# The first stage's attention denominators in f16 halves, with the residual in three buffers

## The edit

In `phase_direct` the denominators' factors, q (held in RF, f32) and the per-head sums of k (DF, f32), are each split into two f16 halves, and three f16 products take the place of one f32 product, as `phase_out` has it already. ScalarE writes the high half of a chunk of q (RH), GpSimd the low half; the low half lies in the tiles TV that hold transposed v in another part of the image. Parts of the splitting of the next image's x (chunks 4 to 7) move into the first steps of the attention. The residual tile XR has three buffers and its loads are issued earlier. One constant tile (gavg) goes away, its factor is applied on VectorE.

```diff
-        XR = [sb(f"XR{i}", [128, 2, CHUNK], f32) for i in range(2)]
+        XR = [sb(f"XR{i}", [128, 2, CHUNK], f32) for i in range(3)]
+        RH = [sb(f"RH{i}", [128, 2, CHUNK], f16) for i in range(2)]
+        def RL(n, t, at=0, u=4):
+            return view(TV[t], (n % 2 == 0) * 520 + at * 130, (130, u), (1, 128))
+        DM = sb("DM", [128, 2, 2, 16], f16)
...
# SyncE
                     if i % 2 and s >= 2:
                         store_o(b, s - 2)
-                    if i % 2 and s < NCH:
+                    if i % 2 == 0 and 3 <= s < NCH:
                         load_xr(b, s)
...
                     for T in range(3, 6):
+                        if T == 5:
+                            for n in range(3):
+                                load_xr(b, n)
                         store_grid(b, T)
...
# GpSimd
+                def direct_q_low(b, n):
+                    pool.wait_ge(den_full.sem, den_full.at(b, n - 2))
+                    for t in range(2):
+                        pool.wait_ge(rs_high.sem, rs_high.at(b, 2 * n + t))
+                        pool.tensor_tensor(RL(n, t), view(RF, t * NPIX + n * CHUNK, (128, 4), (1, 128)),
+                                           view(RH[n % 2], t * CHUNK, (128, 4), (1, 128)), ALU.subtract)\
+                            .then_inc(rs_low.sem, 1)
...
                 def attend(b, i):
                     n = i // 2 - 1
+                    if i % 2 == 0 and 2 <= i // 2 + 1 < NCH:
+                        direct_q_low(b, i // 2 + 1)
...
                         for i in range(ATTEND):
                             attend(b - 1, i)
-                    if more:
-                        for n in range(NCH):
-                            split_x(b + 1, n)
+                            for n in range(INSIDE, NCH):
+                                if i == (0, 1, 3, 5)[n - INSIDE]:
+                                    split_x(b, n, high=n < EARLY)
+                    for t in range(2):
+                        if more:
+                            for n in range(INSIDE // 2):
+                                split_x(b + 1, t * INSIDE // 2 + n)
+                        direct_q_low(b, t)
...
# ScalarE
+                def direct_q_high(b, n):
+                    act.wait_ge(den_full.sem, den_full.at(b, n - 2))
+                    act.wait_ge(q_relu.sem, q_relu.at(b, NCH + n))
+                    for t in range(2):
+                        act.activation(RH[n % 2][:, t, :], RF[:, t, cols(n)], ACT.Copy).then_inc(rs_high.sem, 1)
...
+                    if i % 2 and 2 <= s + 2 < NCH:
+                        direct_q_high(b, s + 2)
...
+                        if attends and i in (1, 3):
+                            x_high_late(b, EARLY + i // 2)
...
# VectorE
+                        if attends and i in (2, 4):
+                            x_low(b, EARLY + i // 2 - 1, 0)
...
# TensorE
                     for p4 in range(4):
                         for t in range(2):
                             c = (p4 * 2 + t) * 16
-                            ins = nc.tensor.matmul(ps(("den", n))[:, c:c + 16],
-                                                   view(RF, t * NPIX + n * CHUNK + p4 * 128, (1, 128)), DF[:, t, :],
-                                                   start=True, stop=True)
+                            q = RH[n % 2][:, t, p4 * 128:(p4 + 1) * 128], RL(n, t, p4, 1)
+                            ins = matmul_pairs(nc, ps(("den", n))[:, c:c + 16], q, (DM[:, t, 0, :], DM[:, t, 1, :]), True, True)
                     ins.then_inc(den_full.sem, 1)
```

More of the change, by code:

```diff
@@ L95, in normalised_attention_tiles @@
 def normalised_attention_tiles(sb, images):
+    dsum = [sb(f"dsum{i}", [128, 128], f32) for i in range(images)]
+    rden = [sb(f"rden{i}", [128, 128], f32) for i in range(2)]
+    BD, BDT = (dsum[0], rden[1]) if images == 1 else (sb("BD", [128, 128], f32), sb("BDT", [128, 128], f32))
     return dict(
-        dsum=[sb(f"dsum{i}", [128, 128], f32) for i in range(2)],
-        rden=[sb(f"rden{i}", [128, 128], f32) for i in range(2)],
+        dsum=dsum, rden=rden, BD=BD, BDT=BDT,
         rdx=[sb(f"rdx{i}", [128, 8 * 128], f32) for i in range(2)],
@@ L164, in phase_direct @@
         GN_BANK = 3
-        LINKS = 16
+        LINKS = 20
+        EARLY, INSIDE = 6, 4
         wp = sb("wp", [128, 2, 256], f32)
@@ L169, in phase_direct @@
         zero_ready, grids_zeroed, ones = signal("zero_ready", 1), signal("grids_zeroed", 3), signal("ones", 2)
-        const_in, const_done = signal("const_in", 4, 16), signal("const_done", 1)
+        const_in = signal("const_in", 4, 16)
         taps_in, pad_zeroed, pad_chain = signal("taps_in", 2, 16), signal("pad_zeroed", 2), signal("pad_chain", 1)
@@ L177, in phase_direct @@
         xf_done = signal("xf_done", 16)
-        xn_done = [signal(f"xn_done{i}", NCH) for i in range(2)]
+        xn_done = [signal(f"xn_done{i}", n) for i, n in enumerate((NCH, EARLY))]
+        xn_late = signal("xn_late", NCH - EARLY)
         xl_done = [signal(f"xl_done{i}", NCH) for i in range(2)]
@@ L188, in phase_direct @@
         we_full, we_high, we_low = signal("we_full", 2), signal("we_high", 2), signal("we_low", 2)
-        df_ready = signal("df_ready", 2)
+        dm_ready = signal("dm_ready", 2)
+        rs_high, rs_low = signal("rs_high", 16), signal("rs_low", 16)
         den_full, den_read, rd_done, rx_done = (signal(n, NCH) for n in ("den_full", "den_read", "rd_done", "rx_done"))
@@ L192, in phase_direct @@
         qh_done, ql_done, o_full, o_done = (signal(n, 16) for n in ("qh_done", "ql_done", "o_full", "o_done"))
-        xr_in = [signal(f"xr_in{i}", NCH // 2, 16) for i in range(2)]
-        xr_out = [signal(f"xr_out{i}", NCH // 2, 16) for i in range(2)]
+        XR_USES = (3, 3, 2)
+        xr_in = [signal(f"xr_in{i}", n, 16) for i, n in enumerate(XR_USES)]
+        xr_out = [signal(f"xr_out{i}", n, 16) for i, n in enumerate(XR_USES)]
         def place(first, T, n):
@@ L265, in load_xr @@
                 def load_xr(b, n):
-                    sp.wait_ge(xr_out[n % 2].sem, xr_out[n % 2].at(b, n // 2 - 1))
-                    sp.dma_start(XR[n % 2][:], dview(K.xp, b * (C * NPIX) + n * CHUNK,
+                    sp.wait_ge(xr_out[n % 3].sem, xr_out[n % 3].at(b, n // 3 - 1))
+                    sp.dma_start(XR[n % 3][:], dview(K.xp, b * (C * NPIX) + n * CHUNK,
                                                     (NPIX, 128), (128 * NPIX, 2), (1, CHUNK)))\
-                        .then_inc(xr_in[n % 2].sem, 16)
+                        .then_inc(xr_in[n % 3].sem, 16)
                 def store_o(b, n):
@@ L273, in store_o @@
                     sp.dma_start(dview(K.x1a, b * (C * NPIX) + n * CHUNK,
-                                       (NPIX, 128), (128 * NPIX, 2), (1, CHUNK)), XR[n % 2][:])\
-                        .then_inc(xr_out[n % 2].sem, 16)
+                                       (NPIX, 128), (128 * NPIX, 2), (1, CHUNK)), XR[n % 3][:])\
+                        .then_inc(xr_out[n % 3].sem, 16)
                 def store_kernels(t):
@@ L341, in _ @@
                     sp.wait_ge(s.sem, s.at(0, 3 * BLK - 1))
-                for s in xr_out:
-                    sp.wait_ge(s.sem, s.at(NB - 1, NCH // 2 - 1))
+                for s, n in zip(xr_out, XR_USES):
+                    sp.wait_ge(s.sem, s.at(NB - 1, n - 1))
             @block.gpsimd
@@ L416, in attend, with high_done, split_x @@
                                                A["qhl"][n % 2][:, t, 0, :], ALU.subtract).then_inc(ql_done.sem, 1)
[L418 to L423, removed]
+                def high_done(n):
+                    return (xn_done[1], n) if n < EARLY else (xn_late, n - EARLY)
+                def split_x(b, n, high=True, low=True):
+                    done, i = high_done(n)
+                    if high:
+                        pool.wait_ge(xf_done.sem, xf_done.at(b, 2 * n + 1))
+                        pool.wait_ge(p_full.sem, p_full.at(b - 1, 5 * NCH + n))
+                        pool.tensor_tensor(XH[:, 1, cols(n)], X[:, 1, cols(n)], view(zero, 0, (0, CHUNK)), ALU.add)\
+                            .then_inc(done.sem, 1)
                     if low:
-                        pool.wait_ge(xn_done[1].sem, xn_done[1].at(b, n))
+                        pool.wait_ge(done.sem, done.at(b, i))
                         pool.tensor_tensor(XL[:, 1, cols(n)], X[:, 1, cols(n)], XH[:, 1, cols(n)], ALU.subtract)\
@@ L496, in repeat_reciprocals, with x_high_late @@
                                    ACT.Copy).then_inc(rx_done.sem, 1)
+                def direct_q_high(b, n):
[3 more added lines that the diff above has]
+                        act.activation(RH[n % 2][:, t, :], RF[:, t, cols(n)], ACT.Copy).then_inc(rs_high.sem, 1)
+                def x_high_late(b, n):
+                    x_high(b, n)
+                    act.wait_ge(xf_done.sem, xf_done.at(b, 2 * n + 1))
```

(44 more changed lines are left out.)

4 lines of the change are left out of this document (1 added, 3 removed).

## The program it belongs to

```python
x = x + _L0_conv_ref(_gn(x), w_qkv, w_dw, w_pw, w_proj)      # layer 0; x is 8 x 256 x 64 x 64, f32
x = x + _L1_conv_ref(_gn(x), weight, bias)                   # layer 1: a 3x3 convolution in f16
...
qkv = _conv2d(x, w_qkv)                                      # inside _L0_conv_ref
agg = _conv2d(_conv2d(qkv, w_dw, groups=3 * td, pad=2), w_pw, groups=3 * HEADS)
ms = jnp.concatenate([qkv, agg], axis=1)                     # 64 groups of q, k, v, 8 channels each
q = jax.nn.relu(q)
k = jax.nn.relu(k)
v = jnp.pad(v, ((0, 0), (0, 0), (0, 0), (0, 1)), constant_values=1.0)
kv = jnp.einsum('bgnd,bgne->bgde', k, v)
out = jnp.einsum('bgnd,bgde->bgne', q, kv)
out = out[..., :-1] / (out[..., -1:] + EPS)                  # the last column is the denominator
return _conv2d(out, w_proj)
```

## Where the time went without the edit

| what | value |
| --- | --- |
| time, median of 3 (lowest to highest) | 3094.04 us (3090.94 to 3103.84) |
| the profiled execution: its own time, its span in the profile | 3100.67 us, 3098.9 us |
| busy share of the whole span: TensorE, VectorE, ScalarE, GpSimd | 93%, 72%, 48%, 46% |
| the same in 140 to 1015 us, images 1 to 6 of the first stage (by window sums) | 94%, 63%, 52%, 27% |
| granted TensorE clock in those windows, share of full speed | 0.99 to 1.00 |

### Its profile

The page is one execution under the profiler, slowest core; times in us unless marked ns, Lnnn a source line. Parts: engine busy times, 40 slices in busy tenths (PEclk is TensorE's granted clock), DMA queues, the critical chain, the costliest instruction groups (busy, mean ns, idle before and its releaser), DMA issues. The chain is left out here.

```text
span 3098.9 us, 70753 instructions
## 1 busy us (share of the span) xinstructions
PE 2875.3 (93%) x28192; PEld 1902.3 (61%) x28192; DVE 2239.4 (72%) x3341; ACT 1476.2 (48%) x2166; POOL 1413.1 (46%) x907
## 2 busy tenths in 40 slices
PE   5999999999999996999999999999969999999999
PEld 2666565656566664777777777777744544554554
DVE  5665665657566645888898989888578777877773
ACT  5636454555545443565656565655434323332230
POOL 8423131314040403876776777766355434344340
PEclk9999999999999997999999999999979999999999
DMA  7684756666666537777777777777343433343331
GB/s 227 223 259 138 213 163 185 182 193 190 183 184 176 164 131 201 166 171 164 171 170 165 171 164 170 165 166 169 92 154 103 137 117 123 119 141 130 116 116 68
DMA packets 287995, 499.00 MB, mean 161 GB/s; under 512 B 16945, under 2 KB 192177, under 8 KB 275377
## 3 DMA queue, kind: packets, MB, share of 16 engines
q1 hardware_dynamic: 287664, 494.31, 58.0%
HBM read 268.67 MB, written 225.57 MB: 159 GB/s over the span
## 5 line engine op out<-in xcount | busy, mean ns | idle before, releaser
L1864 PE MATMUL bank<-o_XQ,o_w 128*128 128x512 f16 x2304 | 517.4, 383 | 4.2 <-POOL o_XQ L1487 3.9
L1091 POOL TENSOR_TENSOR c_Xq<-c_Pq,c_Xq 128x1088 f16<-128x1088 f32 x128 | 352.6, 2776 | 154.2 <-ACT c_Xq L1112 154.2
L1091 POOL TENSOR_TENSOR c_Xv<-c_Pv,c_Xv 128x1088 f16<-128x1088 f32 x128 | 346.6, 2738 | 128.5 <-ACT c_Xv L1112 128.5
L1864 PEld LDWEIGHTS bank<-o_XQ,o_w 128*128 128x128 f16 x2304 | 225.1, 98 | 273.8 <-issue 9.8
L415 POOL TENSOR_TENSOR d_qhl<-d_qf,d_qhl 128x512 f16<-128x512 f32 x128 | 145.6, 1159 | 368.1 <-ACT d_qhl L502 368.1
L118 PE MATMUL bank<-d_XH,d_wqh 128*128 128x512 f16 x768 | 292.8, 381 | 20.2 <-issue 10.3
L118 PE MATMUL bank<-c_W5k,c_Xk 128*128 128x128 f16 (+1 forms) x2048 | 277.2, 207 | 26.6 <-DVE c_Xk L1165 20.1
L1165 DVE TENSOR_TENSOR c_Xk<-c_Pk,c_Xk 128x1088 f16<-128x1088 f32 x128 | 298.6, 2334 | 0.1
L119 PE MATMUL bank<-d_XH,d_wql 128*128 128x512 f16 x768 | 292.8, 381 | 0.0
L120 PE MATMUL bank<-d_XL,d_wqh 128*128 128x512 f16 x768 | 292.6, 381 | 0.0
L118 PE MATMUL bank<-c_W5v,c_Xv 128*128 128x128 f16 (+1 forms) x2048 | 277.8, 207 | 14.7 <-issue 14.7
(11 more groups left out here) (183 smaller groups left out, 8320.8 us busy)
## 6 DMA issues: line engine op xcount, KB each, us to landing
grids<-d_G SPq DMA_DIRECT2D x64, 1156.0 KB, 10.1
grids<-d_G SPq DMA_DIRECT2D x16, 2312.0 KB, 11.2
c_Pk<-grids SPq DMA_DIRECT2D x32, 1156.0 KB, 8.9
c_Pv<-grids SPq DMA_DIRECT2D x32, 1156.0 KB, 8.6
c_Pq<-grids SPq DMA_DIRECT2D x32, 1156.0 KB, 10.5
d_X<-xp SPq DMA_DIRECT2D x32, 1024.0 KB, 13.0
d_XR<-xp SPq DMA_DIRECT2D x64, 512.0 KB, 4.3
x1a<-d_XR SPq DMA_DIRECT2D x64, 512.0 KB, 6.0
```

The lines of the kernel that those rows point to most:

```text
L1091: pool.tensor_tensor(rows_of_blocks(kind, odd, i, 1), grid_rows(kind, odd, i), rows_of_blocks(kind, odd, i, 0), ALU.subtract).then_inc(spl ...
L1864: ins = nc.tensor.matmul(ps(("c", i))[:], w1[:, tap * 2 + kt, mt * 128:(mt + 1) * 128], view(XQ[par], kt * PADW * PADW + (8 * n + tap // 3 ...
```

## Expected

TensorE was taken to bound the first stage; 70 us from denominators plus 10 from the residual less 15 of waits made 65 us, 3094 - 65 = 3029 us, 8 times in 10 between 3010 and 3055 us.

## On the chip

The edit saved 1.3% of the run time.

| | kernel before | kernel after |
| --- | --- | --- |
| median of 4 executions each (lowest to highest), us | 3092.49 (3090.16 to 3103.84) | 3054.72 (3051.91 to 3059.36) |
| ratio, 95% interval | | 0.9872 (0.9849 to 0.9895) |
| the profiled execution: its own time, its span, us | 3100.67, 3098.9 | 3052.24, 3050.4 |
| first stage ends (last output product of the last image), us | 1209.0 | 1160.0 |
| all that follows, us | 1889.9 | 1890.4 |

The change makes the kernel 38 us faster by the medians, and all of it is won in the first stage: what follows is as long as before. The two traces differ by more (48.5 us) than the medians, because the traced execution of before took 3100.67 us, above its median, and that of after a little less than its own.

What follows compares the result with a forecast made beforehand.

Steps and rivals of the forecast that it cites:

- the three terms: First stage: 70 us gained by f16 denominators, 10 us by residual buffers and earlier loads, 15 us lost to new waits.
- The products free 70 us of TensorE's stream: First stage's denominators: f16 products take 0.61 us for 1.70, 1.09 us less a chunk, 70 us over 64 chunks.
- The residual's wait gives back 10 us: First stage: third residual buffer and earlier loads remove most of VectorE's 81.1 us wait, 14.1 reaching TensorE; 10 us counted.
- New waits cost 15 us: First stage: new operations on GpSimd and VectorE's load in the shorter period lose 15 us of the gain to waits.
- GpSimd is short of time in the first periods of an image: First three periods: moved splits of x come on top of GpSimd's 4.6 us a chunk, in periods of about 6.7 us.
- the forecast shortage: Last image, where no projections run: GpSimd's 4.6 us a chunk exceeds TensorE's 4.1 us.
- VectorE comes close to the shorter period: First stage: VectorE's work nearly fills the shorter chunk period of about 6.7 us; part of the 15 us of waits.
- The way to a slower kernel: First stage: GpSimd's queue delays low halves every chunk, period 0.3 us above 7.79 us, 3113 us; chance of slower 0.03.

Runs made afterwards that it cites:

- the second trace of the kernel after: The kernel after, unchanged, timed and traced again beside the kernel with only the residual's part of the change; 3057.25 us, ratio 0.9822.

## Looking back

### Why the prediction was right, and where it was not

The forecast was 3029 us, in 3010 to 3055; the time is 3054.72 us, at the very edge. The direction was right, and so was the time that the products release on TensorE. Two of the three terms were far off, and their errors partly cancel; that the time still lies inside the range is luck, as the same kernel took 3057.25 us in another set. The gain itself depends on the set, since the kernel before varies: 38 us here, 57 us there.

**The main cause of the outcome**, as the runs show it: the larger part of the gain is the residual, not the denominators. With the three residual buffers and the earlier loads alone, the kernel took 3075.55 us beside 3102.38 us for the kernel before (27 us), and 3074.27 beside 3113.88 us in another set (40 us). The f16 products take 71 us off TensorE, but with the rest of the change and without the residual's part they bring 9 us (3093.41 us beside 3102.38), and on top of the residual's part 17 us (3057.25 against 3074.27 us). Most of the 71 us is lost again, to waits of TensorE for the other engines and to the lower clock behind these waits. About half of this loss is shown to come from making the halves of q; most of the rest goes with idle stretches of VectorE whose cause is open.

- *The products free 70 us of TensorE's stream.* Right: start to start, the denominators took 111.1 us before and 40.3 us after, 0.60 us a chunk for 1.70, and late in an image the chunk period is 6.69 us for 7.79, as forecast from the same products in the last stage. That the stage would get shorter by nearly as much did not hold.
- *The residual's wait gives back 10 us.* Mis-sized, too small. The residual's part alone shortens the first stage by 23 us in the traces: 16.5 us less idle, and 6.4 us because the output products behind each stall no longer run at the lower clock. The forecast took TensorE's 14.1 us of waiting for the upper bound and left out the clock.
- *New waits cost 15 us.* This is the step that failed, by size. Between the kernel with the residual's part alone and the kernel after, the attention stretches of the first stage shrink by 24 us (655.6 to 631.5), where the products alone released 71. TensorE's idle time in them rose from 8.7 to 42.9 us (34 us), the projections from 304.4 to 315.0 us, mostly at the lower clock (11 us), and the spread products by 2 us. That is 47 us for the 15.
- *GpSimd is short of time in the first periods of an image.* Right in kind: in an image's first 40 us it was busy for 36.1 and TensorE lost 5; in the next 40 us TensorE had no gap. With its low halves of q left out the stage ended 18 us earlier. But one cannot take that as the whole: GpSimd was then busy for 24.4 of those 40 us and TensorE still lost 3.6. With ScalarE's high halves left out too, the stage ended 28 us earlier (26 of the 47 us in the stretches). In the last image the forecast shortage did not show: GpSimd was busy for 36 of 53 us, and that stretch still fell from 60.5 to 53.2 us.
- *VectorE comes close to the shorter period.* Not as meant. Where TensorE has no gap VectorE is busy for 30.8 of 40 us. Of the 21 us that both halves of q leave unexplained, the largest piece is TensorE waiting 12.3 us for q that VectorE scales, and all of it follows five stretches in which VectorE stands idle for 3.4 to 4.5 us ahead of a reciprocal, with nothing in the profile that it waits for. The kernel after has such stretches too (17.1 us), the kernel before has none. Their cause is open.
- *What was not seen*: ScalarE gets two more copies for each of two chunks inside the last eight projections of an image (two of its copies of x leave), where it has no gap. They delayed the eviction that frees a bank, and TensorE stood for up to 2.5 us, 7.3 us in three images. Moving one pair of them behind those projections removed this stall, but the waits for GpSimd grew in its place and the stage ended just 4 us earlier.
- *The way to a slower kernel*, a GpSimd that holds up every chunk, did not occur: in the later chunks of an image GpSimd is busy for 17.6 of 40 us.

Whether the two parts reinforce each other is not settled. The ratios of the parts alone multiply to 0.9911 x 0.9968 = 0.9879, which is the 0.9872 of the whole; timed together, the products were worth 17 us on top of the residual's part where they had been worth 9 us without it. Nor was each part of the change taken back by itself: the moved splits of x, and the one buffer of the denominators' sums where there were two, stayed in all runs with the new products.

### What to carry to other kernels

When work is taken off the bounding engine, price the new period against every ring of buffers beside it: with two residual buffers left, TensorE's wait for the residual grew from 14.1 to 24.2 us, and 71 us less work made the kernel only 9 us faster. Sum the helpers' load over the stretch in which it falls, not over the whole period: GpSimd is busy for 490 of the stage's 1160 us, but for 34 to 38 of the first 40 us of an image, and there the gain is lost. Then look behind the wait: an engine that comes late may have stood idle itself, as VectorE did here. And price a stall of the bounding engine above its idle time, since the clock can fall behind it.

### What the hardware showed that was not expected

A stall that seems short can cost most of its length again in clock. In the kernel after TensorE stood idle for 2.49 us ahead of an image's first projection. Its timeline there, and behind a wait of 1.70 us later in the image:

```profile
705.54 0.46 PE L119 MATMUL bank<-d_XH,d_wqh 128*128 128x512 f16 x1 [2.49 <-DVE d_G L690]
705.79 0.63 PE L120 MATMUL bank<-d_XH,d_wql 128*128 128x512 f16 x1
706.22 0.63 PE L121 MATMUL bank<-d_XL,d_wqh 128*128 128x512 f16 x1
...
726.96 0.39 PE L119 MATMUL bank<-d_XH,d_wqh 128*128 128x512 f16 x1 [1.70 <-POOL d_XL L457]
727.19 0.38 PE L120 MATMUL bank<-d_XH,d_wql 128*128 128x512 f16 x1
```

And the windows around the first of them (the granted clock is the third number from the end):

```profile
704.00:705.50 1.50, 0.00 (x0) 0.00 (x0) 0.76 (x2) 0.99 (x3) 1.50 (x2) 1.00 0.00 0
705.50:707.00 1.50, 1.46 (x4) 0.57 (x5) 0.27 (x1) 0.00 (x0) 1.42 (x2) 0.57 0.12 38
707.00:708.50 1.50, 1.50 (x23) 0.88 (x22) 0.00 (x0) 0.17 (x1) 1.50 (x3) 0.50 1.00 344
708.50:710.00 1.50, 1.50 (x16) 0.73 (x14) 0.99 (x2) 0.43 (x1) 1.50 (x2) 0.79 1.04 353
710.00:711.50 1.50, 1.50 (x11) 0.68 (x10) 0.95 (x2) 1.13 (x2) 1.42 (x3) 1.00 1.09 291
```

Behind the first wait the clock is granted at 0.50 of full speed, that is 1.2 GHz of 2.4, and the products start 0.43 us apart where they start 0.22 us apart at full clock; some 4 us later it is back. Behind the wait of 1.70 us it stays at full. By the windows, the lost share of clock is 1.5 x (0.43 + 0.50 + 0.21) = 1.7 us on top of the 2.49 us. The length of the wait alone does not tell which it will be: behind a wait of 1.60 us in the same trace the clock fell to 0.50, and behind one of 2.89 us in the second trace of the kernel after it stayed at full. The two waits, each with a window behind it:

```profile
855.09 0.18 PE L119 MATMUL bank<-d_DM,d_RH 128*128 128x16 f16 x1 [1.60 <-POOL d_TV L429]
857.00:859.00 2.00, 2.00 (x7) 0.94 (x6) 1.97 (x4) 2.00 (x5) 2.00 (x3) 0.50 1.02 369
...
998.10 0.17 PE L119 MATMUL bank<-d_DM,d_RH 128*128 128x16 f16 x1 [2.89 <-POOL d_TV L429]
998.00:1000.00 2.00, 1.90 (x34) 1.73 (x35) 1.08 (x2) 0.00 (x0) 2.00 (x2) 1.00 0.03 8
```

Small f16 products with new weights each start 25 ns apart (0.60 us for 24), though the trace has the weight load of each busy for 96 ns on average. The Trainium skill, "TensorE: Matmul & The Clock Gate", section "Wait — 56ns, not 53.3ns?", says that start to start does not fall below about 25 ns however small a matmul is; the trace agrees.

GpSimd and VectorE slow each other where both split x. In the kernel after, GpSimd's timeline across the end of such an overlap, and a subtraction of VectorE's beside GpSimd and one while GpSimd is idle:

```profile
701.79 1.49 POOL L453 TENSOR_TENSOR d_XH<-d_X,d_zero 128x512 f16<-128x512 f32 x1
...
704.80 1.04 POOL L453 TENSOR_TENSOR d_XH<-d_X,d_zero 128x512 f16<-128x512 f32 x1
...
701.07 1.30 DVE L677 TENSOR_TENSOR d_XL<-d_X,d_XH 128x512 f16<-128x512 f32 x1 [0.26 <-ACT d_XH L491]
...
716.66 0.68 DVE L677 TENSOR_TENSOR d_XL<-d_X,d_XH 128x512 f16<-128x512 f32 x1
```

The same copy takes 1.49 us beside VectorE's subtractions and 1.04 us without them; VectorE's subtraction takes 1.30 us and 0.68 us. The Trainium skill, "SBUF — State Buffer", section "Who interferes with whom", says that a VectorE instruction with two inputs in SBUF contends with a GpSimd instruction that reads SBUF. The trace agrees in where it happens. The kernel before has it too: after the first 150 us 24 of its 50 copies took 1.48 to 1.49 us, in the kernel after 12 of 38. So it is not what the change added; how much of the lost time hangs on it was not tried.
